# Products and transposes ahead of the state sums, and one dt projection inside the scan

### Which function is being tuned?

```
dt  = softplus(dbc[..., :16] @ dt_proj_w.T + dt_proj_b)
dA  = exp(dt[..., None] * A)                         # 16 states, 256 channels
dBu = dt[..., None] * B[:, :, None, :] * xs[..., None]
h_t = dA_t * h_(t-1) + dBu_t                         # along the sequence
y   = einsum("blds,bls->bld", h, C) + xs * D
y   = y * silu(z)                                    # then out_proj; two directions are added
```

### What was edited?

On TensorE, step k of the scan now has the order: first product of step k+1, transposes, (in step 0) the last two chunks of direction 1's dt projection, the sum of step k-2, second product, expert matmuls. The dt projection of direction 1 leaves its place ahead of the first transposes: its first two chunks follow the two products of step 0, and all four use PSUM banks 0 and 1. VectorE evacuates them in scan step 0, two after each scan. VectorE also makes the diagonals of step 1 after the first transposes are copied, not before. ScalarE takes the logarithm of a softplus chunk in the step in which the chunk begins, between its decays and its diagonal copies, where before it opened the next step.

```diff
@@ -82,7 +82,7 @@
 HEAD = ["ln1 centered", "ln1 rstd", "qk", "v", "scores a", "softmax a"]
 TURNS = [("turn a", 0), ("weigh a", 0), ("turn a", 1), ("scores b", 0), ("weigh a", 1), ("scores b", 1)]
 AFTER = ["softmax b", "turn b", "weigh b", "out", "ln2 centered", "ln2 rstd"]
-LAST = ["convolved 0", "x_proj 0", "dt 0", "convolved 1", "softplus", "x_proj 1", "turn B", "dt 1", "turn u", "scan begins"]
+LAST = ["convolved 0", "x_proj 0", "dt 0", "convolved 1", "softplus", "x_proj 1", "turn B", "turn u", "scan begins"]
 PRE = ["project 0", "gates 0", "conv 0", "project 1", "conv 1", "convolved 0", "gates 1"] + LAST[1:]
 
 IN_ORDER = ["project 0", "gates 0", "project 1", "gates 1"], ["project 0", "gates 0", "gates 1", "project 1"]
@@ -339,7 +339,7 @@
 
         def dt_bank(img, d, c):
 
-            return (1, 2, 3, 1)[c] if img and d == 0 else c
+            return c % 2 if d else (1, 2, 3, 1)[c] if img else c
 
         def gate_bank(img, n):
 
@@ -778,9 +778,9 @@
                                       start=True, stop=True).then_inc(in_psum, 1)
                 return stage
 
-            def dt_proj(d):
-                def stage(img, k):
-                    for c in range(CHUNKS):
+            def dt_proj(d, chunks=range(CHUNKS)):
+                def stage(img, k):
+                    for c in chunks:
                         _, hf, b = at_chunk(c)
                         pe.wait_ge(dtr_ready, signal(dtr_ready, img, HALVES * d + hf + 1))
                         if d == 0 and img:
@@ -793,7 +793,7 @@
                             pe.wait_ge(heads[1].t_ready, HALVES)
                         if d:
 
-                            pe.wait_ge(sp_raw, signal(sp_raw, img, CHUNKS))
+                            pe.wait_ge(sp_raw, signal(sp_raw, img, CHUNKS + max(0, c - 1)))
                             if img:
                                 pe.wait_ge(cwt_ready, signal(cwt_ready, img))
                         pe.matmul(ps[:, dt_bank(img, d, c), :], dt_t[96:96 + RANK, d, b, :], half(dtr[d], hf)[96:96 + RANK, :],
@@ -833,7 +833,7 @@
                         pe.wait_ge(ut_ready, signal(ut_ready, img, HALVES * (BLK * d + b + 1)))
                 if k == 0:
 
-                    pe.wait_ge(sp_raw, signal(sp_raw, img, SP))
+                    pe.wait_ge(sp_raw, signal(sp_raw, img, CHUNKS))
                 else:
                     pe.wait_ge(h_scanned, signal(h_scanned, img, unit(k - 1, i) + 1))
                 for q in range(QB):
@@ -874,21 +874,22 @@
             def scan_begins(img, k):
                 for i in range(SPP):
                     product(img, 0, i)
+                dt_proj(1, range(2))(img, 0)
 
             def scan(img, k):
-                if k >= SUM_LAG:
-                    sum_states(img, k - SUM_LAG)
-                if k == STEPS:
-                    for at in range(STEPS - SUM_LAG + 1, STEPS):
-                        sum_states(img, at)
                 if k + 1 < STEPS:
                     product(img, k + 1, 0)
                 if k in TURN_AT:
                     turn_u(img, *TURN_AT[k])
+                if k == 0:
+                    dt_proj(1, range(2, CHUNKS))(img, 0)
+                for at in range(k - SUM_LAG, STEPS if k == STEPS else k - SUM_LAG + 1):
+                    if at >= 0:
+                        sum_states(img, at)
+                if k + 1 < STEPS:
+                    product(img, k + 1, 1)
                 for i in e_steps(img, k):
                     hidden(0, i)
-                if k + 1 < STEPS:
-                    product(img, k + 1, 1)
                 for at in range(k - E_SLAG, k if k == STEPS else k - E_SLAG + 1):
                     for i in e_steps(img, at):
                         summed(0, i)
@@ -971,7 +972,7 @@
                       "out": attention_out, "ln2 centered": ln2_centered, "ln2 rstd": ln2_rstd, "fc1 0": fc1(0), "fc1 1": fc1(1),
                       "fc2": fc2, "fold mamba": fold_mamba, "ln3 centered": ln3_centered, "ln3 rstd": ln3_rstd,
                       "project 0": project(0), "project 1": project(1), "x_proj 0": x_proj(0), "gates 0": gates(0), "gates 1": gates(1), "dt 0": dt_proj(0),
-                      "x_proj 1": x_proj(1), "dt 1": dt_proj(1), "turn B": turn_b, "turn u": first_turn, "scan begins": scan_begins, "scan": scan, "out_proj": out_proj,
+                      "x_proj 1": x_proj(1), "turn B": turn_b, "turn u": first_turn, "scan begins": scan_begins, "scan": scan, "out_proj": out_proj,
                       "ln5 centered": ln5_centered, "ln5 rstd": ln5_rstd, "logits": logits, "gate rows": gate_rows, "hidden": hidden, "summed": summed}
             for name, img, k in SCHEDULE:
                 if name in stages:
@@ -1210,10 +1211,10 @@
                 if k in SOFT_AT:
                     softplus(img, SOFT_AT[k], 0)
                     softplus(img, SOFT_AT[k], 1)
-                if k - 1 in SOFT_AT:
-                    softplus(img, SOFT_AT[k - 1], 2)
                 if k + 1 < STEPS:
                     decays(img, k + 1)
+                if k in SOFT_AT:
+                    softplus(img, SOFT_AT[k], 2)
                 if k + ND < STEPS and act_builds(img, k + ND):
                     build(img, k + ND)
                 if k in TURN_AT:
@@ -1409,7 +1410,6 @@
                     dve.wait_ge(diag_act, signal(diag_act, img))
                 dve.tensor_copy(b_t[:], bt_ps).then_inc(bt_ready, 1)
                 build(img, 0)
-                build(img, 1)
 
             def build(img, k):
 
@@ -1426,11 +1426,12 @@
             def first_turn(img, k):
                 dve.wait_ge(ut_psum, signal(ut_psum, img, HALVES))
                 dve.tensor_copy(u_t[0][:, 0].rearrange("p q c -> p (q c)"), ps[:, FIRST_T:FIRST_T + 2, :].rearrange("p f t -> p (f t)")).then_inc(ut_ready, HALVES)
-
-            def raw(d):
-
-                def stage(img, k):
-                    for c in range(CHUNKS):
+                build(img, 1)
+
+            def raw(d, chunks=range(CHUNKS)):
+
+                def stage(img, k):
+                    for c in chunks:
                         _, hf, b = at_chunk(c)
                         dve.wait_ge(dt_psum, signal(dt_psum, img, CHUNKS * d + c + 1))
                         dve.tensor_scalar(half(dt[d][:, 2 * b, :], hf), ps[:, dt_bank(img, d, c), :], dt_b[:, d, b:b + 1], None,
@@ -1488,10 +1489,14 @@
                     return
                 softplus_in_scan(img, k, 0)
                 states(img, k, 0)
+                if k == 0:
+                    raw(1, range(2))(img, 0)
                 softplus_in_scan(img, k, 1)
                 if k + ND < STEPS:
                     build(img, k + ND)
                 states(img, k, 1)
+                if k == 0:
+                    raw(1, range(2, CHUNKS))(img, 0)
                 softplus_in_scan(img, k, 2)
                 if k == STEPS - 1:
                     last = hb[:, unit(k, 1) % NHB, :]
@@ -1568,7 +1573,7 @@
             stages = {"fold head": fold_head, "ln1 rstd": ln1_rstd, "qk": qk, "v": v, "scores a": shifts(0), "softmax a": sums(0),
                       "scores b": shifts(2), "softmax b": sums(2), "out": residual, "ln2 rstd": ln2_rstd, "fc2": fc2,
                       "fold mamba": fold_mamba, "ln3 rstd": ln3_rstd, "conv 0": conv(0), "conv 1": conv(1),
-                      "dt 0": raw(0), "softplus": softpluses, "turn B": turn_b, "turn u": first_turn, "dt 1": raw(1), "scan": scan, "out_proj": out_proj,
+                      "dt 0": raw(0), "softplus": softpluses, "turn B": turn_b, "turn u": first_turn, "scan": scan, "out_proj": out_proj,
                       "ln5 rstd": ln5_rstd, "logits": gate, "gate rows": gate_rows, "hidden": hidden, "summed": summed}
             for name, img, k in SCHEDULE:
                 if name in stages:
```

### Where does the old version spend its time?

One profiled execution on the slowest core, in us unless ns is written; L12 is line 12 of the kernel. 1 busy time (PEld: TensorE's weight loads), 2 busy tenths in 40 slices (PEclk: granted clock), 3 DMA queues, 4 the chain that ended last, 5 costly groups with the idle time before them and its releaser, 6 DMA issues.

```text
span 761.8 us, 22494 instructions; the slowest of 8 cores (754.8 to 761.8 us)
## 1 busy us (share of the span) xinstructions
PE 650.8 (85%) x9976; PEld 347.4 (46%) x9976; DVE 548.8 (72%) x492; ACT 483.0 (63%) x867; POOL 409.6 (54%) x208
## 2 busy tenths in 40 slices
PE   6857799897878789888977868787899999989998
PEld 2733444346454455545323445444545444444443
DVE  1488613878888899989466799898999997141343
ACT  3424475787696879865484486968687877343332
POOL 1495101005878688979200078777899999235000
PEclk9889899985888979999996689898999999999999
DMA  8000000021444434343000233333443342013321
GB/s 248 22 0 2 1 1 0 0 58 36 106 106 106 106 106 122 100 112 86 0 0 1 85 78 106 107 108 91 109 119 93 91 112 71 30 41 93 88 69 55
DMA packets 21235, 54.61 MB, mean 72 GB/s; under 512 B 3474, under 2 KB 4770, under 8 KB 21138
## 3 DMA queue, kind: packets, MB, share of 16 engines
q1 hardware_dynamic: 21138, 53.17, 26.3%
HBM read 47.07 MB, written 1.38 MB: 64 GB/s over the span
## 4 chain that ended last, share of the span: by engine, by line
PE 59%; DVE 19%; ACT 10%; issue 5%; DMA 3%; POOL 3%; SPq 1%; DVEq 0%; ACTq 0%; POOLq 0%
PE ps L844 11%; PE ps L870 10%; DVE arena L1474 10%; PE ps L965 7%; PE ps L949 6%; PE ps L857 3%; ACT arena L1195 2%; POOL arena L1654 2%; ACT arena L1178 2%; PE ps L707 2%; PE ps L589 2%; PE ps L760 2%; PE ps L716 2%; PE ps L901 2%; PE ps L799 2%
## 5 line engine op out<-in xcount | busy, mean ns | idle before, releaser
L1654 POOL TENSOR_TENSOR arena<-arena 128x1024 f32<-128x1024 f32 x126 | 298.3, 2380 | 160.5 <-DVE arena L1474 154.6
L1474 DVE TENSOR_TENSOR_SCAN arena<-arena,ps 128x1024 f32<-128x1024 f32 x128 | 289.2, 2276 | 18.0 <-PE ps L844 9.0
L844 PE MATMUL ps<-arena 64*64 64x64 f32 x8192 | 162.2, 232 | 57.2 <-DVE arena L1474 40.5
L844 PEld LDWEIGHTS ps<-arena 64*64 64x64 f32 x8192 | 144.2, 144 | 126.7 <-issue 58.5
L1195 ACT ACTIVATE arena<-arena,a_neg 128x1024 f32<-128x1024 f32 x128 | 141.4, 1139 | 18.6 <-DVE arena L1474 17.7
L870 PE MATMUL ps<-arena,sum_w 128*64 128x512 f32 x512 | 133.9, 644 | 1.7 <-DVE arena L1500 1.5
L1178 ACT ACTIVATE arena<-sum_w,b_t 128x64 f32<-128x64 f32 x376 | 94.6, 335 | 11.7 <-PE ps L844 11.6
L1243 ACT ACTIVATE arena<-ps,vec 128x512 f32<-128x512 f32 x64 | 43.9, 687 | 81.2 <-PE ps L949 81.2
L1667 POOL TENSOR_TENSOR arena<-arena,w_head 128x512 f32<-128x512 f32 x32 | 51.7, 1615 | 28.8 <-ACT arena L1243 28.3
L949 PE MATMUL ps<-x_in,w 128*128 128x512 f32 x128 | 67.1, 612 | 0.0
L965 PE MATMUL ps<-arena,w 128*128 128x512 f32 x128 | 66.7, 612 | 0.0
(11 more groups left out here) (160 smaller groups left out, 743.6 us busy)
## 6 DMA issues: line engine op xcount, KB each, us to landing
arena<-bc_dram SPq DMA_DIRECT2D x128, 256.0 KB, 4.1
w_head<-cw_dram SPq DMA_DIRECT2D x32, 256.0 KB, 3.3
arena<-arena SPq DMA_DIRECT2D x36, 128.0 KB, 3.7
x_in<-in_x SPq DMA_DIRECT2D x2, 512.0 KB, 6.5
w<-in_W SPq DMA_DIRECT2D x1, 1024.0 KB
out<-y SPq DMA_DIRECT2D x4, 256.0 KB, 2.8
w_mamba<-in_mamba SPq DMA_DIRECT2D x1, 768.0 KB
w_head<-in_head SPq DMA_DIRECT2D x1, 576.0 KB, 7.1
```

Of the source, the lines that this page charges most:

```text
L844: mm = pe.matmul(to[CG * j:CG * j + CG, q, :], u_t[d][rows, b, q, CG * i:CG * i + CG], diag[rows, k % ND, j, q, :], start=True, stop=True)
L1474: dve.tensor_tensor_scan(hb[:, n % NHB, :], da[:, n % NDA, :], u_banks(i), 0.0, ALU.mult, ALU.add).then_inc(h_scanned, 1)
L1654: pool.tensor_tensor(hb[:, n % NHB, :], hb[:, n % NHB, :], cb[:, k % NC, :], ALU.mult).then_inc(hc_ready, 1)
```

### How long did it take before?

| what | value |
|---|---|
| time, median of 3 runs | 765.57 us (762.08 to 769.48) |
| profiled execution | 763.57 us, slowest core's span 761.8 us |
| TensorE matmul busy | 650.8 us (85%) |
| VectorE busy | 548.8 us (72%) |
| ScalarE busy | 483.0 us (63%) |
| GpSimd busy | 409.6 us (54%) |
| VectorE scans (L1474) | 128 of 2276 ns, 289.2 us busy, 18.0 us idle ahead of them |
| state sums (L870) | 512 matmuls, 133.9 us busy |
| products (L844) | 8192 matmuls, 162.2 us busy |
| mean granted TensorE clock, core 0 | 0.913 |

### Faster or slower?

Change in run time: +3.6%.

The changed kernel takes 794.99 us as the median of 4 runs, against 767.53 us for the kernel before (4 runs, one more than in the table above). The ratio is 1.0356, 95% interval 1.0295 to 1.0417: slower by 3.6%, about 27 us. The profiled execution took 791.08 us. Where the experiments ran, the kernel before took 783.47 us and some cores of every profiled run showed a lower granted clock than the others, so ratios there go by that time, and spans are compared on cores at a clock of 0.91 or more.

The account below looks back on a forecast made before the run. VectorE's scans were taken to bound the kernel, 128 of 2.28 us with only 18.0 us idle ahead. Savings of about 11 us against costs of about 20 gave 8 to 9 us slower: 774 us, range 763 to 783.

Parts of the forecast that it names:

- main mechanism: In image 0's plain steps, a scan waits for the sum that must first read its buffer: 5.4 us against 4.95.
- the cost of the openings: Where a new block opens, skip products stand in the ring: 1 to 2 us each time, less existing idle, 3.
- the ring: Scan 2.3, product 1.1, sum 1.9 us, then the next scan's buffer: about 5.4 us per step against 4.95.
- other steps with transposes: Steps 4, 5, 10, 11, 16, 17: half of eight transposes in the ring, about 1.1 us lost each, 13 over both images.
- plain steps from 19 on: Some ten plain steps of image 0 lose 0.45 us each to the ring, 4.5 us.
- term for the first scan: First scan about 4 us earlier, less four evacuations, 2.72 us, between scans: 1.5 us saved per image.
- case for no loss: Sums finish earlier, the ring stays hidden, only savings count: 756 us; within 1% 0.4, faster by over 1% 0.1.
- Image 1's late steps: Late scan steps of image 1: bound elsewhere, so no loss from the ring was counted.
- steps with softplus: Scan steps with softplus: long enough to hide the ring, unless TensorE falls to the low clock.
- The dt projection: First transposes no longer behind direction 1's dt product: first scan about 4 us earlier, evacuations of 2.72 us between scans.
- The logarithm: ScalarE takes each log ahead of its diagonal copies: about 4 us of VectorE's 5.5 us wait saved per image, 8 in all.

### Why was the prediction wrong?

The prediction was 774 us (763 to 783), slower by 8 to 9 us; measured was 795 us, slower by 27. Its direction and its main mechanism held, its size did not: the step that failed is the cost of the openings, the steps in which a new block's skip products join the ring, put at 5 us and measured at 19.6 us.

The main cause of the loss is TensorE's new order in a step. The states lie in six buffers, so the scan of step k+1 overwrites what the sum of step k-2 reads, and has to wait for that sum. Before, the sum ran while the scan of step k ran. Now it stands behind the first product of step k+1, which waits for that scan to end. Scan, product, sum and the next scan became a ring. VectorE waits 49.5 us for sums, where before its scans were idle 18.0 us in all, none of it put down to sums. With the old order put back alone the kernel took 0.984 of the time of the kernel before (755.5 us on 767.5); with the new order alone in the kernel before it took 1.031 (791.4 us). The new order thus costs 24 us by itself; in the changed kernel it also takes away the 12 us that the other edits gain under the old order (795.0 against 755.5 us).

The scan has 32 steps for each image, two scans a step. The changes of the parts, from the starts of the first scan of each step (before on core 0, after on core 6, spans 761.8 and 789.4 us):

| part, both images | predicted | measured |
|---|---|---|
| openings: steps 2, 10, 18, 26, in which a new block's four skip products (the term `xs * D`) go ahead of its first sum | about 5 us | +19.6 us |
| other steps with transposes (4, 5, 11, 16, 17) | about 11 us | +12.7 us |
| plain steps from 19 on | 4.5 us | +5.0 us |
| steps 6, 8 and 12, which waited for the logarithm | -8 us | -10.6 us |
| first scan earlier (-12.8), step 0 longer (+12.9) | -3 us | +0.1 us |
| rest, after the last scan (+1.4) among it | 0 | +0.7 us |

The prediction had 3 us for openings and 13 us for six steps with transposes; step 10 is both, and its 2 us stand here with the openings. Its terms add up to 9.5 us and not to 8 to 9, in its term for the first scan 4 less 2.72 leaves 1.3 and not 1.5, and its case for no loss (the savings alone count) comes to 755 us and not 756; none of this matters beside the miss. The measured column sums to 27.5 us, the difference of the two spans.

- **Plain steps, without transposes, skip products or softplus: right.** The sum of row durations gave 5.4 us for the ring, and a plain step of image 0 takes 5.50 us where it took 4.95. Image 1's late steps, with 6.85 us already longer than the ring, lose nothing in all (0.5 us less), and steps with softplus on VectorE stay at about 6.15, as was said.
- **Steps with transposes: right.** The prediction put half of a block's transposes into the ring and said 1.1 us; steps 5 and 11 take 6.15 us in both images, against 4.98 to 5.11 before.
- **Openings: the term that was mis-sized.** The prediction said that the skip products cost "1 to 2 us each time, less what is idle there already: 3". With 2 us for the transposes of step 10, that is 5; measured are 19.6 us for the eight, and VectorE's idle time ahead of the scans that follow them went from 9.5 to 30.9 us. Two sizes were wrong. First, the skip products themselves: four take 1.98 us at the full clock and up to 3.78 at the low one, 22.9 us over the eight openings, where 1 to 2 us each would be about 12. To take them halfway between the two clocks was near the mean, 2.86 us; but even the prediction's own 3.54 us at the low clock and half of it at the high one give 1.8 to 3.5 and not 1 to 2. Second, an opening also pays for the ring of a plain step, about 0.55 us each or 4.4 in all, which was counted for plain steps alone. As an estimate from these rows, 22.9 and 4.4 and 2.2 for step 10's transposes (1.12 us in each image), less the 9.5 of old idle time, make 20.0 us. At step 10 the new line behind the scan is product 1.99, transposes 1.12, skip products 3.40, sum 1.94 us, and the step grows from 6.85 to 10.58; before, VectorE scanned while most of this ran. With the skip products alone moved out of the ring, the eight openings took 52.9 us, 20.1 less than in the changed kernel, and the median span of die 0's cores fell from 785.7 to 766.1 us, with 759.0 in the kernel before.
- **The clock at an opening.** The windows about step 10 in the changed kernel (us, the engines' busy time with their counts, PEclk, DMA share, GB/s) show what TensorE did before its clock fell:

```profile
236.00:241.00 5.00, 4.19 (x136) 2.56 (x136) 5.00 (x6) 4.03 (x10) 3.92 (x3) 1.00 0.59 157
241.00:244.00 3.00, 0.25 (x9) 0.28 (x13) 3.00 (x3) 2.02 (x8) 2.68 (x3) 0.80 0.22 51
244.00:250.00 6.00, 6.00 (x74) 3.56 (x72) 2.38 (x2) 2.67 (x3) 4.40 (x2) 0.53 0.32 91
```

TensorE worked 0.25 us in the 3 us in which it waited for a scan that came late, behind VectorE's multiplication of the finished block with the gate. Then it ran at 0.53 of full speed, near its lower level of 1.2 GHz, for the very chain that the next scan waits for. The Trainium skill, "TensorE: Matmul & The Clock Gate", section "What's actually happening", says that the gate sets 1.2 or 2.4 GHz by how busy TensorE has lately been; the trace agrees, with 1.00 before the gap and 0.53 after it. With the skip products ahead of the first product, TensorE had work in the gap, the clock stayed at 1.00, and product, transposes and sum took 1.16, 0.71 and 1.94 us. Before the change the clock fell at step 10 too, to 0.57 from 240 to 244 us, but there the slow skip products ran beside a scan. The clock is only a part of the loss: step 18 of both images and step 26 of image 1, whose skip products took 1.98 us, still grew by 1.4 to 2.2 us each.
- **The dt projection: wrong by 3 us.** The prediction let the first scan start about 4 us earlier and charged 2.72 us for the four evacuations (copies of dt results out of PSUM) between scans. The first scans did come earlier, 5.2 and 7.6 us, but step 0 grew by 6.8 and 6.1 us, because VectorE also waits for the dt matmuls there (3.8 us in image 0). In kernels with the old place of the dt projection the first scan came at 174.9, 176.2 and 179.7 us; this spread is nearly as large as the 5.2 us, so how much of them is the move's own is not shown. With the dt projection put back alone, the cores of die 1 spanned 785.7 us in the median, against 784.2 at nearly the same clock: nothing gained or lost beyond 1.5 us.
- **The logarithm: near in the table, in part by luck.** The prediction took 8 us off because ScalarE makes the logarithm earlier; the three steps that waited for it are 10.6 us shorter. But with the new order of TensorE alone, and the logarithm where it was, VectorE's wait for it fell from 11.3 to 2.0 us as well. Steps 4 to 6 of image 0 together took 18.4 us before, 18.1 with the new order alone and 17.9 in the changed kernel, so what step 6 no longer waits is about what steps 4 and 5 are longer. Under the old order the move does save: with the sums first again and the logarithm moved, these three steps took 15.6 us and the wait was 1.1 us. That the longer steps give ScalarE the time to catch up is the likely reason; it was not tried by itself.

The Trainium skill, "Perfetto Trace Analysis", section "Optimization Strategy", says that the same gap repeating on the engine that should be saturated can mean too few buffers for the next tile. The trace agrees: the same 0.45 us stands ahead of the first scan in one plain step after another. With the old order put back, and still six buffers, the gap was gone, so here the order was enough to remove it. More than six state buffers were not tried.

### What carries over to other kernels?

Before one engine's instructions are reordered, write down for each moved one not only what it needs but who waits for it, buffers that it frees included; a sum that nobody reads soon may still be what lets the next step overwrite its input. Add up the ring this makes in every kind of step, not in the plain one alone: the rare steps with extra work in the ring cost more here than all plain ones, 19.6 us against 5.0. Work whose inputs are ready, like the skip products, belongs in the gap ahead of the wait, where it is hidden and keeps TensorE's clock up.

### What did the runs show of the hardware that was not expected?

At step 10 TensorE came back from a gap with 0.25 us of work in 3 us and ran the next 6 us at a granted clock of 0.53, so that the same product took 1.99 us and not 1.16, and four transposes 1.12 and not 0.71, the times of the same step with the skip products in the gap. The mean granted clock of the slowest core was 0.918 after and 0.913 before, so the mean does not show it: the clock fell where a chain was waited for.
